# LayerNorm moments of the second layer's odd pairs: from VectorE in the second layer to ScalarE in the first

## The diff under test

The moments of the odd pairs are now taken by ScalarE, during the first layer. A first pass (`Identity`, scale -1/(16 D), with an accumulator) gives minus a sixteenth of the mean; a second pass (`Square`, scale 1/16, that value as bias, with an accumulator) gives the variance. The pass of sums is put into odd steps ahead of the relu of the next pair (`relu_T`), the pass of squares into even steps ahead of the copy of V. The last odd pair but one is treated at the end of the first layer, and the last one after step 2 of the second layer. GpSimd forms the arguments and the roots for four odd pairs at a time, in the first layer's steps 11, 19 and 27 and in the second layer's step 11. VectorE's `moments_odd` and GpSimd's single roots are gone.

```diff
+        def sums_odd(act, i):
+
+            act.wait_ge(l0_x_done, 2 * i + 2)
+            act.wait_ge(l1_odd_squares, since(i))
+            for g in range(2):
+                ins = nc.scalar.activation(odd_terms[:, g, :], x_of(2 * i + 1, g), ACT.Identity, scale=-1.0 / (16 * D),
+                                           accum_out=mean_odd[:, bass.ds(2 * i + g, 1)])
+            ins.then_inc(l1_odd_sums, 1)
+
+        def squares_odd(act, i):
+
+            act.wait_ge(l1_odd_sums, i + 1)
+            for g in range(2):
+                ins = nc.scalar.activation(odd_terms[:, g, :], x_of(2 * i + 1, g), ACT.Square, scale=1.0 / 16,
+                                           bias=mean_odd[:, bass.ds(2 * i + g, 1)], accum_out=var_odd[:, bass.ds(2 * i + g, 1)])
+            ins.then_inc(l1_odd_squares, 1)
+
+        def root_odd(pool, q):
+
+            pool.wait_ge(l1_odd_squares, 4 * q + 4)
+            part = slice(8 * q, 8 * q + 8)
+            nc.gpsimd.tensor_scalar(nmean_odd[:, part], mean_odd[:, part], 16.0, None, ALU.mult)
+            nc.gpsimd.tensor_scalar(vare_odd[:, part], var_odd[:, part], EPS, None, ALU.add).then_inc(l1_odd_args, 1)
+            pool.wait_ge(l1_odd_args, q + 1)
+            nc.gpsimd.tensor_tensor(rstd_odd[:, part], vare_odd[:, part], mhalf[:, :], ALU.pow).then_inc(l1_odd_root, 1)
...
             if p % 2:
-                b = (p // 2) % 2
-                pool.wait_ge(l1_rstd_ready, p // 2 + 1)
-                scalars = [(nmean[:, b, g:g + 1], rstd[:, b, g:g + 1]) for g in range(2)]
+                pool.wait_ge(l1_odd_root, p // 8 + 1)
+                scalars = [(nmean_odd[:, p - 1 + g:p + g], rstd_odd[:, p - 1 + g:p + g]) for g in range(2)]
...
-        def moments_odd(dve, i, g):
-
-            b = i % 2
-            if g == 0 and i < 2:
-                dve.wait_ge(l0_xn_ready, PAIRS - 1 + i)
-            elif g == 0:
-                dve.wait_ge(l1_xn_ready, 2 * i - 2)
-            ins = nc.vector.bn_stats(stats[:, b, g, :], x_of(2 * i + 1, g))
-            if g == 1:
-                ins.then_inc(l1_step, 1)
-                dve.wait_ge(l1_step, 2 * i + 1)
-                for g in range(2):
-                    ins = nc.vector.bn_aggr(mv[:, b, g, :], stats[:, b, g, :])
-                ins.then_inc(l1_step, 1)
-                root_argument(dve, i, l1_step, l1_stats_ready, b)
...
-                def step(p, b):
+                def step(p, b, i=None):
                     copy_t(p)
                     relu_high(p + 1, 1 - b)
                     relation_high(p - 1)
                     squares(p - 1, 1 - b)
+                    if i is not None and b:
+                        sums_odd(act, i)
                     relu_T(p + 1, 1 - b)
+                    if i is not None and not b:
+                        squares_odd(act, i)
                     copy_v(p)
 
                 for p in range(1, 7):
-                    step(p, p % 2)
+                    step(p, p % 2, (p - 3) // 2 if p > 2 else None)
                     if p < 6:
                         weight_high(p - 1)
                 with act.Fori(3, PAIRS // 2 - 1) as j:
-                    step(2 * j + 1, 1)
-                    step(2 * j + 2, 0)
+                    step(2 * j + 1, 1, j - 1)
+                    step(2 * j + 2, 0, j - 1)
                 copy_t(PAIRS - 1)
                 relation_high(PAIRS - 2)
                 squares(PAIRS - 2, 0)
+                sums_odd(act, PAIRS // 2 - 2)
+                squares_odd(act, PAIRS // 2 - 2)
                 copy_v(PAIRS - 1)
...
                     if p % 8 == 1 and p > 1:
                         root_even(pool, p // 8 - 1)
+                    if p % 8 == 3 and p > 3:
+                        root_odd(pool, p // 8 - 1)
...
                 for p in range(PAIRS - 1):
                     step(p)
+                    if p == 2:
+                        sums_odd(act, PAIRS // 2 - 1)
+                        squares_odd(act, PAIRS // 2 - 1)
...
-                    if p % 2 and p + 2 < PAIRS:
-                        root_odd(pool, p + 2)
-                    elif p == 8:
+                    if p == 8:
                         root_even(pool, PAIRS // 8 - 1)
+                    if p == 11:
+                        root_odd(pool, PAIRS // 8 - 1)
...
                     if p >= 1:
                         scores(p - 1)
-                    if p + 3 < PAIRS:
-                        if p == 5:
-                            moments_even(dve, PAIRS // 2 - 1)
-                        if p % 2 == 0 and p > 0:
-                            moments_odd(dve, p // 2 + 1, 1)
-                        elif p % 2 and p + 4 < PAIRS:
-                            moments_odd(dve, p // 2 + 2, 0)
+                    if p == 5:
+                        moments_even(dve, PAIRS // 2 - 1)
```

More of the change, by code:

```diff
@@ L73, in gnn_stack_kernel @@
         rstd_even = sb("rstd_even", [128, PAIRS])
+        odd_terms = sb("odd_terms", [128, 2, D])
+        mean_odd = sb("mean_odd", [128, PAIRS])
+        var_odd = sb("var_odd", [128, PAIRS])
+        vare_odd = sb("vare_odd", [128, PAIRS])
+        nmean_odd = sb("nmean_odd", [128, PAIRS])
+        rstd_odd = sb("rstd_odd", [128, PAIRS])
         stats = sb("stats", [128, 4, 2, 6])
@@ L218, in gnn_stack_kernel @@
         l1_even_step, l1_even_stats, l1_even_root = sem("l1_even_step"), sem("l1_even_stats"), sem("l1_even_root")
+        l1_odd_sums, l1_odd_squares, l1_odd_args, l1_odd_root = sem("l1_odd_sums"), sem("l1_odd_squares"), sem("l1_odd_args"), sem("l1_odd_root")
         l2_stats_ready, l2_rstd_ready, l2_shift_ready = sem("l2_stats_ready"), sem("l2_rstd_ready"), sem("l2_shift_ready")
@@ L314, in root_even @@
             nc.gpsimd.tensor_tensor(rstd_even[:, part], vare_even[:, part], mhalf[:, :], ALU.pow).then_inc(l1_even_root, 1)
-        def root_odd(pool, p):
-            inverse_root(pool, p // 2, l1_stats_ready, l1_rstd_ready, (p // 2) % 2)
+        def sums_odd(act, i):
[18 more added lines that the diff above has]
+            nc.gpsimd.tensor_tensor(rstd_odd[:, part], vare_odd[:, part], mhalf[:, :], ALU.pow).then_inc(l1_odd_root, 1)
         def centre_first(pool, p, turned, freed):
             if p % 2:
-                b = (p // 2) % 2
-                pool.wait_ge(l1_rstd_ready, p // 2 + 1)
-                scalars = [(nmean[:, b, g:g + 1], rstd[:, b, g:g + 1]) for g in range(2)]
+                pool.wait_ge(l1_odd_root, p // 8 + 1)
+                scalars = [(nmean_odd[:, p - 1 + g:p + g], rstd_odd[:, p - 1 + g:p + g]) for g in range(2)]
             else:
@@ L659, in _ @@
                         root_even(pool, p // 8 - 1)
+                    if p % 8 == 3 and p > 3:
+                        root_odd(pool, p // 8 - 1)
                 for n in range(2):
                     inverse_norm(PAIRS - 3 + n)
-                    if n % 2:
-                        root_odd(pool, n)
                     centre_first(pool, n, tr_done, PAIRS - 1 + n)
@@ L805, in _ @@
                         moments_even(dve, p // 2)
-                    elif n == 1:
-                        moments_odd(dve, 0, 0)
-                        moments_odd(dve, 0, 1)
                 relation_low(PAIRS - 1)
-                moments_odd(dve, 1, 0)
-                moments_odd(dve, 1, 1)
                 update(PAIRS - 1)
```

## What the kernel has to compute

```python
def _layernorm(x, axis=-1, eps=1e-05):
    m = jnp.mean(x, axis=axis, keepdims=True)
    v = jnp.var(x, axis=axis, keepdims=True)
    return (x - m) / jnp.sqrt(v + eps)

# first layer: relations from q and k, masked, divided by their norm
h = jnp.maximum(_layernorm(x, axis=-1), 0.0)
x = x + _L0_gnn_ref(h, adj, L0_gnn_Wq, L0_gnn_Wk, L0_gnn_Wv)
# second layer: graph attention
#   h' = h @ W;  e = leaky_relu(s1 + s2) * mask;  att = softmax(e)
#   x = x + elu(att @ h' + beta * h')
h = jnp.maximum(_layernorm(x, axis=-1), 0.0)
x = x + _L1_gnn_ref(h, L1_gnn_W, L1_gnn_a, L1_gnn_beta, adj)
# third layer: normalised adjacency;  fourth layer: masked multi-head attention
```

## The kernel as it stood

| what | value |
| --- | --- |
| median of 3 runs | 724.43 us (724.25 to 724.78) |
| the profiled execution's own time | 724.73 us |
| its span in the trace | 722.7 us |
| TensorE busy | 699.0 us, 97% |
| VectorE busy | 623.9 us, 86% |
| ScalarE busy | 554.1 us, 77% |
| GpSimd busy | 461.7 us, 64% |

### Its profile

How to read it: one execution, slowest core, us unless ns; L and a number is a source line. 1 busy time by engine, 2 the same in 40 slices (tenths; PEclk the granted TensorE clock), 3 DMA queues, 4 the chain that set the end, 5 groups by cost and what they waited for, 6 DMA issues and landing times.

```text
span 722.7 us, 22547 instructions
## 1 busy us (share of the span) xinstructions
PE 699.0 (97%) x6938; PEld 655.3 (91%) x6938; DVE 623.9 (86%) x2618; ACT 554.1 (77%) x1892; POOL 461.7 (64%) x585
## 2 busy tenths in 40 slices
PE   6999999999999999999998999999999999999996
PEld 5999999998788787889998899999999999999995
DVE  5898988886789998689998998989988998988865
ACT  3666565655688888976664988899888988898895
POOL 2455545464477677678884767766677667766762
PEclk9999999999999999999999999999999999999999
DMA  7223300000000000000000000000000000000001
GB/s 243 84 84 98 88 29 0 0 0 1 0 1 2 1 2 0 2 1 1 0 0 1 17 18 31 29 29 15 29 29 29 27 18 29 29 29 16 31 32 44
DMA packets 21710, 20.30 MB, mean 28 GB/s; under 512 B 2449, under 2 KB 21649, under 8 KB 21649
## 3 DMA queue, kind: packets, MB, share of 16 engines
q1 hardware_dynamic: 19456, 18.16, 8.0%
q10 hardware_dynamic: 2192, 1.44, 0.7%
HBM read 11.21 MB, written 8.39 MB: 27 GB/s over the span
## 4 chain that ended last, share of the span: by engine, by line
PE 87%; DVE 6%; ACT 3%; issue 2%; DMA 1%; POOL 0%; ACTq 0%; DVEq 0%
PE bank L395 43%; PE bank L1278 8%; PE bank L385 5%; PE bank L166 5%; PE bank L1264 5%; PE bank L1288 4%; PE bank L478 4%; PE bank L835 4%; PE bank L425 3%; PE bank L375 3%; DVE xs L853 1%; PE bank L459 1%; DVE att L1041 1%; ACT prob L1374 1%; PE bank L873 1%
## 5 line engine op out<-in xcount | busy, mean ns | idle before, releaser
L1374 ACT ACTIVATE prob<-wide,small 128x128 f32<-128x128 f32 x504 | 195.7, 396 | 2.1 <-DVE small L1486 2.1
L1449 POOL TENSOR_TENSOR prob<-prob,small 128x512 f32<-128x512 f32 x127 | 132.2, 1042 | 100.1 <-DVE small L1500 98.1
L1486 DVE CUSTOM_DVE_ANT_0 wide<-bank,mbias 128x128 f32<-128x128 f32 x512 | 115.2, 285 | 0.1
L1374 ACT ACTIVATION_READ_ACCUMULATOR prob<-wide,small 128x1 f32 x504 | 97.9, 194 | 0.0
L155 POOL TENSOR_TENSOR rstd<-vare,mhalf 128x2 f32<-128x2 f32 x104 | 73.6, 708 | 19.8 <-DVE vare L144 19.6
L1278 PE MATMUL bank<-ident,prob 128*128 128x128 f32 x512 | 72.8, 275 | 3.5 <-POOL prob L1449 3.2
L634 POOL TENSOR_TENSOR rnorm<-norm,mhalf 128x2 f32<-128x2 f32 x32 | 22.3, 695 | 81.3 <-ACT relsq L575 81.3
L129 DVE BATCH_NORM_STATS2 stats<-xs 128x6 f32<-128x256 f32 (+1 forms) x176 | 65.5, 413 | 5.4 <-DMA xs<-in_x_dram 4.5
L239 POOL TENSOR_SCALAR xn<-xs,nmean,rstd 128x256 f32<-128x256 f32 x120 | 65.4, 554 | 5.5 <-POOL rstd L155 5.5
L1394 ACT COPY probT<-bank 128x512 f32<-128x512 f32 x96 | 52.4, 580 | 19.6 <-PE bank L1278 19.6
L1278 PEld LDWEIGHTS bank<-ident,prob 128*128 128x128 f32 x512 | 59.0, 141 | 4.9 <-POOL prob L1449 4.8
(11 more groups left out here) (168 smaller groups left out, 1930.9 us busy)
## 6 DMA issues: line engine op xcount, KB each, us to landing
out_dram<-xs SPq DMA_DIRECT2D x31, 256.0 KB, 2.1
xs<-in_x_dram SPq DMA_DIRECT2D x29, 256.0 KB, 2.7
xs<-in_x_dram ACTq DMA_DIRECT2D x1, 512.0 KB, 7.2
xs<-in_x_dram ACTq DMA_DIRECT2D x1, 256.0 KB, 3.8
wq<-in_L_gnn_Wq_dram SPq DMA_DIRECT2D x1, 256.0 KB, 3.4
wk<-in_L_gnn_Wk_dram ACTq DMA_DIRECT2D x1, 256.0 KB, 4.7
wv<-in_L_gnn_Wv_dram SPq DMA_DIRECT2D x1, 256.0 KB, 5.3
w<-in_L_gnn_W_dram SPq DMA_DIRECT2D x1, 256.0 KB, 7.0
```

The costliest lines, as they stand in the source:

```text
L1374: ins = nc.scalar.activation(prob[:, r, i, :], wide[:, r, i, :], ACT.Exp, bias=nmax[r][:, i:i + 1], scale=-1.0, accum_out=rsum[r][:, i:i + 1])
L1449: nc.gpsimd.tensor_tensor(prob[:, r, :, :], prob[:, r, :, :], rinv[r].unsqueeze(2).to_broadcast([128, QUAD, N]), ALU.mult).then_inc(prob_r ...
L1486: nc.vector.tensor_tensor_reduce(out=wide[:, r, i, :], in0=SS[r][:, i * N:(i + 1) * N], in1=mbias[:, :], scale=-1.0, scalar=3e38, op0=ALU. ...
```

## Forecast, written ahead of the run

TensorE sets the pace, so the gain was bounded by its five waits for xs (1.9 us), counted as 1.6 us: 724.43 - 1.6 + 0.35 = 723.2 us, range 722.3 to 725.2 us.

## Measured

The kernel needs nearly the same time, 0.39% less.

The changed kernel takes 721.98 us (median of 5 runs, 721.4 to 722.14) beside 724.78 us for the kernel before (5 runs, 724.25 to 725.3): ratio 0.9961, 95% interval 0.9950 to 0.9972.

The account below looks back on a forecast made before the run.

Parts of the forecast that it names:

- the sum: Whole kernel: 724.43 us less 1.6 us of TensorE's waits plus 0.35 us lost on ScalarE gives 723.2 us.
- The relief of VectorE: Second layer: odd pairs' statistics leave VectorE, so TensorE's five waits for xs go, a gain of about 1.6 us.
- VectorE's other savings: Second layer: the rest of the statistics work taken off VectorE is off the path and gains nothing.
- ScalarE in the first layer: First layer: passes estimated at 0.85 us, 1.0 us with bias, fit ScalarE's 1.28 us idle slot; TensorE should not notice.
- The rival: First layer: register-addressed passes and semaphore round overrun the slot by 0.2 us in 30 steps, about 729 us; slower 0.15.
- ScalarE at the second layer's start: Last odd pair's passes, some 1.9 us ahead of the first attT copy, exceed 1.56 us idle: about 0.35 us lost, once.

## Looking back

### Why the prediction was wrong, though its mechanism held

**Main cause of the measured outcome.** The kernel gained from two independent things. One is VectorE's relief in the second layer. The other, about half of the whole, is that the change's new tiles push the operands behind them to other addresses. Declared and unused in the old kernel, the new tiles alone gave 724.18 to 722.30 us, 1.9 us; the change with those tiles declared last, so that nothing moves, gave 722.44 us, 1.7 us. The sum is 3.6 us, and the whole change on that chip gave 3.5 us (720.70 us). The forecast had only the first of the two. The first measurement gave 2.8 us and not 3.5: in four of its five executions of the changed kernel TensorE's granted clock fell near the end, from 1.00 to 0.50. By its two traces this costs the changed kernel 1.1 us; in the kernel before, the executions with the fall took 0.7 us longer. That explains a part of the difference.

**The step that failed: the sum counts only the work that moves.** The forecast took off 1.6 us of waits and added 0.35 us for a new wait. The six new tiles, and with them every stretch in which no instruction changed, stood in it at nothing, without a reason given. They were worth 1.9 us: in the traces the stretch up to the second layer's first turn of attention lost 0.58 us and the fourth layer, where no instruction changed, 1.17 us between its first and last scores. Its step went from 10.19 and 10.22 us to 10.16 us, with TensorE busy all the time in both. One unused tile of 128 bytes in the old kernel did the same (721.99 beside 724.22 us), one of 2,048 bytes did not (724.12 us). The range's low end, 722.3 us, left 2.1 us below the time before for everything, and the two effects together are more.

**The relief of VectorE: right, and nearly of the size forecast.** TensorE had waited five times in the second layer for VectorE's late write of the layer's result into xs. The forecast priced these waits by how much longer than 3.78 us they made the steps, 1.6 us in all, and the trace bears this sum out. After the change 0.2 us in one wait is left of 1.9 us, and the second layer is 1.10 us shorter from its first turn of attention to the third layer's first product, where 1.6 - 0.35 = 1.25 us had been forecast. With VectorE's old work put back into the changed kernel the five waits came back, 1.9 us, the second layer grew by 1.49 us and the time by 1.66 us (722.36 against 720.70 us). GpSimd's single roots, which the change also takes away, had no share in those waits: that run was without them too.

**VectorE's other savings: right that they were off the path.** VectorE has 25.8 us less to do and the layer gained 1.1 us. VectorE now waits 29.2 us for TensorE in that stretch, where it waited 14.0 us before; the step of 3.78 us between two turns of attention stayed as it was.

**ScalarE in the first layer: right.** The forecast said that ScalarE's new passes fit into its idle time and that TensorE does not notice. The slot of 1.28 us ahead of the copy of V took the sums (0.80 us measured, 0.85 estimated) and the squares, with 0.48 and 0.32 us to spare. The rival, that register addresses and the semaphore overrun the slot, at about 729 us, did not happen. The stretch from the first m_qk product to the second layer took 177.47 us with the new tiles alone and 177.52 us with the whole change, so the added work cost nothing there.

**ScalarE at the second layer's start: right, a little too dear.** The forecast had the last odd pair's passes overrun ScalarE's idle time by 0.35 us. The last odd pair's passes ran from 188.38 to 190.41 us and held the first copy of attT back; TensorE waited 0.27 us, where 0.35 us had been forecast, once.

**What stays open.** By what rule of the address the products differ, and whether it is the same for every operand, was not tried: no run moved one tile by itself. In the fourth layer the three groups of twelve products with hTs, whose start modulo 256 went from 32 to 160, take 0.014 to 0.017 us less each, and the group with oTs, which went from 160 to 32, takes 0.005 us more. This fits the offset within 256 bytes. But all these tiles moved together, and in the third layer the eight plain float32 products of nadjT with xn, whose start also went from 32 to 160, take 0.99 us where they took 0.98 us. The change without the shift gained 1.7 us by its times, and its trace shows 1.1 us in the second layer. Some 0.2 us more lie outside the traced span: time less span is 1.8 us in all kernels with the change's instructions and 2.0 to 2.1 us in those without them. The rest, 0.3 to 0.4 us, is not explained; it lies within the interval of the ratio.

### What to carry to other kernels

A change that declares a tile moves every tile behind it, and that alone was worth as much as the work it was made for: build the declaration without the work once, and declare new tiles last when the work alone is to be judged. Price relief of an engine by the waits of the engine that sets the pace (here 1.9 us in five waits), not by the work removed (25.8 us). Work fits into a waiting engine's slot as long as some wait for the same releaser is left behind it (1.28 us before; 0.32 us after).

### What the runs showed of the hardware that was not expected

Float32r products on TensorE take slightly different times by where their operands start in SBUF: twelve of them 1.54 us with hTs at 32 modulo 256 and 1.52 us with hTs at 160, which makes 10.20 or 10.16 us per step of the fourth layer and about 1.9 us over the kernel, alike in all traces with the same placement. TensorE counts as fully busy in both, so neither waits nor busy shares show it; the period does. The Trainium skill, in "SBUF — State Buffer", Specifications, gives SBUF cachelines of 16 bytes, with a penalty for crossing to a new line. Both starts of hTs are multiples of 32 bytes, so by that rule the two placements would cost the same; the measured 10.20 and 10.16 us differ, and something beyond the line of 16 bytes decides here. A shift of all these tiles by 128 bytes gave the whole effect, and one by 2,048 bytes none.

The granted clock fell to 0.50, which is 1.2 GHz, in the last microseconds of some executions and not of others of the same kernel: in one trace of the change from shortly before 710 to after 712 us. From 708 to 710 us TensorE had been busy for 1.18 us there. In the other trace of the same kernel it had been busy for 1.22 us in the same place and kept 1.00. The one with the fall ended 1.1 us later. A tail with short idle gaps can cost as much as a change of this size gains, so its clock is worth a look before two medians are compared.
